# One wide inverse root on GpSimd for both groups of a pair, in block 1

## The chip, the cores and the metric

The kernel runs on one core of a Trainium2 chip. The metric is the device time of one execution in microseconds (us), median of the runs; lower is better. TensorE, VectorE (DVE in the profile), ScalarE (ACT), GpSimd (POOL) and SyncE (SP, which starts plain DMAs) each work off their own list of instructions in order, and wait for each other by semaphores.

## The reference

The model works on x of 8 x 512 tokens with 128 channels (4096 rows) and has four residual steps. Block 1 of the kernel is the first; its norms are those that the change touches.

```
layer_norm(v) = (v - mean) / sqrt(var + 1e-5)            over the 128 channels
step 1:  z   = layer_norm(x)                             norm "x"
         c   = cumprod(cos(z)) within each of 16 heads of 8
         x1  = layer_norm(z + c) * gamma1 + beta1        norm "a"
         q   = cumprod(cos(x1[:, :16]))
         f   = relu(q @ w1.T + b1) @ w2.T + b2
         x   = x + layer_norm(x1 + f) * gamma2 + beta2   norm "s"
step 2:  x   = x + moe(layer_norm(x))                    norm "n"
step 3:  x   = x + attention(layer_norm(x))              random features, 16 heads
step 4:  x   = x + moe(layer_norm(x))
moe:     logits = v @ Wr.T, top 2 of 8 experts, rows sorted by expert,
         gelu(rows @ W1) @ W2, weighted and added back
```

## The kernel before

The rows lie as 32 tiles of 128 rows (partitions) by 128 channels. Four tiles are a group (`GT = 4`), two groups q = 0, 1 a pair, and block 1 goes over four pairs (`NI = 4`). Norms x, a and s are steps of block 1; norm n prepares the input of the first mixture of experts and is done in the same loop, one pair late. After it come routing, the experts, attention with its own norms (line 595, not touched but for the name of an operand), routing and experts again, and the final sum.

`run_pairs` makes each engine call `first_block` for i = -1, 0, then 1 and 2 in a hardware loop, then 3 and 4. `head` is the front part of pair i + 1 (norms x, a), `tail` the rear part of pair i (the small network and norm s), `late` the rest of pair i - 1 (norm n, logits). The order is written out by hand and is the same in all calls.

A norm passes through three engines. VectorE makes statistics of eight tiles (`ln_stats`, lines 857 to 876), and for each group writes the negated mean (line 874) and the variance plus epsilon (line 875), each 128x4, with a semaphore `var_k` that counts one for each group. GpSimd raises the variance to the power -0.5 (`root`, line 493, operand `neg_half`) and multiplies it with the negated mean (line 494), with a semaphore `rstd_k`, one for each group. ScalarE then applies scale and shift tile by tile: eight activations (`normalised`, line 654), the first four after waiting for group 0, the other four for group 1. VectorE goes on with the result: rounding (line 900) after norm x, the product with gamma (line 882) after a and s. After s GpSimd adds the residual (`xn`, line 510).

GpSimd's list in one call is: roots of x, n, a, s, then the two additions of line 510 and two of line 519. ScalarE's list has relu work of the other pair between its norms, and an activation of line 654 waits there for its turn.

Of the kernel before, what the change touches and what calls it, by code (L numbers as in the profile page):

```python
# [20 lines left out]
ALU = mybir.AluOpType  # L21
# [7 lines left out]
P = 128  # L29
GT = 4  # L30
# [8 lines left out]
def nth(i, q, base=0):  # L39

    return i * 2 + (q + 1 + base)
# [53 lines left out]
def build(nc, x_in, fw1, fb1, fw2, fb2, gamma1, beta1, gamma2, beta2, wq, wk, wv, wo, rf, wr, ew1, ew2, out):  # L95
# [27 lines left out]
    with ExitStack() as ctx:  # L123
        def sb(name, shape, dt=F32):
            return ctx.enter_context(nc.sbuf_tensor(name, shape, dt))
# [4 lines left out]
        def sem(name):  # L130
            return ctx.enter_context(nc.semaphore(name))
# [8 lines left out]
        pcol_i = sb("pcol_i", [P, 1], I32)  # L140
        pcol = sb("pcol", [P, 1])
        half_pi = sb("half_pi", [P, 1])
        neg_half = sb("neg_half", [P, GT])
        kv_mask = sb("kv_mask", [P, HPC, DH])
        head_mask = sb("head_mask", [P, H])
        gb = sb("gb", [P, 5, C])
# [20 lines left out]
        def two(name, shape, dt=F32):  # L167
            return [sb(f"{name}{q}", shape, dt) for q in range(2)]
        pairs = [two(f"pair{n}_", [P, 2, GT, C]) for n in range(3)]

        def halves(n):
            return [[pairs[n][q][:, h, :, :] for q in range(2)] for h in range(2)]
        (yt, rt), x1b = halves(1), halves(2)[1]

        norms = {k: {name: two(f"{name}_{k}", shape) for name, shape in (
            ("stats", [P, GT, 6]), ("mv", [P, GT, 2]), ("var", [P, GT]), ("rstd", [P, GT]), ("neg_mean", [P, GT]), ("shift", [P, GT]))}
            for k in "xasn"}
        ct = two("ct", [P, GT, C])
        sm = two("sm", [P, GT, C])
        q_ang = two("q_ang", [P, 2, GT, NQ])  # L180
# [91 lines left out]
        N = {f"{name}_{k}": sem(f"{name}_{k}") for k in "xasn" for name in ("var", "rstd")}  # L272
# [56 lines left out]


        ATT_POOL, ATT_DVE = 6, 30
        A_POOL, A_DVE = 8, 62

        def run_pairs(eng, work, steps=None, marks=0):

# [11 lines left out]
        def pair_tiles(i, d, q):  # L347
            return bass.ds(i * (2 * GT) + (d * 2 * GT + q * GT), GT)
# [102 lines left out]
        def _(pool):  # L451
            g = nc.gpsimd
            step = Steps(pool, pool_steps)
# [33 lines left out]
            def first_block(i, head, tail, late):  # L487
                def root(k, d):

                    n = norms[k]  # L490
                    for q in range(2):
                        pool.wait_ge(N["var_" + k], nth(i, q, 2 * d))
                        step.after(step.mark(g.tensor_tensor(n["rstd"][q][:, :], n["var"][q][:, :], neg_half[:, :], ALU.pow)))
                        g.tensor_tensor(n["shift"][q][:, :], n["neg_mean"][q][:, :], n["rstd"][q][:, :], ALU.mult)\
                            .then_inc(N["rstd_" + k], 1)

                if head:
                    root("x", 1)
                if late:
                    root("n", -1)  # L500
                if head:
                    root("a", 1)
                if tail:
                    root("s", 0)
                    for q in range(2):
                        pool.wait_ge(x2g_ready, nth(i, q))
                        if late:
                            pool.wait_ge(x_kept, nth(i, q, -2))
                            pool.wait_ge(xf_ready, nth(i, q, -2))
                        g.tensor_tensor(xn[q][:, :, :], x1b[q][:, :, :], xb_all[:, pair_tiles(i, 0, q), :], ALU.add).then_inc(xn_ready, 1)  # L510
                if head:
                    if not tail:
                        pool.wait_ge(weights_in, 16 * 14)
                        step.after(step.mark(g.tensor_tensor(gb[:, B2, :], gb[:, B2, :], gb[:, BE1, :], ALU.add)))
                    for q in range(2):
                        pool.wait_ge(x1g_ready, nth(i, q, 2))
                        if tail:
                            pool.wait_ge(xn_ready, nth(i, q))
                        g.tensor_tensor(x1b[q][:, :, :], sm[q][:, :, :], gb[:, B2, :].unsqueeze(1).broadcast_to([P, GT, C]),
                                        ALU.add).then_inc(x1b_ready, 1)  # L520
                if head and not tail:
                    pool.wait_ge(x_loaded[0], 32)
                    pool.wait_ge(x_loaded[1], 16 * (NG - 2))
                    toks = []
                    for b in range(NG):
                        t = slice(b * GT, (b + 1) * GT)
                        toks.append(step.mark(g.tensor_tensor(xb_all[:, t, :], x_all[:, t, :],
                                                              gb[:, BE2, :].unsqueeze(1).broadcast_to([P, GT, C]), ALU.add)))
                    step.after(toks[-1])
# [61 lines left out]
            def inverse_root_of(w, b):  # L591

                _, _, var_w, neg_w, rstd_w, shift_w = ln[w]
                pool.wait_ge(S["var_" + w], b.n())
                tok = step.mark(g.tensor_tensor(rstd_w[:, :], var_w[:, :], neg_half[:, :], ALU.pow))  # L595
                step.after(tok)
                g.tensor_tensor(shift_w[:, :], neg_w[:, :], rstd_w[:, :], ALU.mult).then_inc(S["rstd_" + w], 1)

# [967 lines left out]
```

## Time and profile before

| what | value |
|---|---|
| time, median of 3 runs | 820.81 us (819.29, 820.81, 821.03) |
| span of the profiled execution | 819.4 us, 10932 instructions |
| busy over the span | PE 508.3, PEld 397.7, DVE 472.3, ACT 349.3, POOL 391.0 us |
| busy from 84 to 117 us, the middle pair of block 1 (33 us) | PE 15.61, DVE 28.39, ACT 21.16, POOL 15.03 us |
| mean granted TensorE clock | 0.821 |

The page gives the profiled execution by its span; there is no separate time for it. PE is TensorE's matmuls, PEld its weight loads. Block 1 takes the first 186 us. A row of the timeline is: start, length (both us), engine, line, operation, output<-inputs, shapes, and in brackets how long the engine had been idle and what ended that. "x8" is eight instructions merged into one row. Where rows name L493 and L494, they are the pow and the product of `root`.

### The profile page before, as it was taken

The page shows a single profiled execution, that of the slowest core. Times are in us where ns is not written, and L with a number is a line of the kernel's source. Part 1 is how long each engine was busy: PE and PEld are TensorE (multiplying, and loading weights), DVE is VectorE, ACT ScalarE, POOL GpSimd, SP SyncE. Part 2 cuts the span into 40 slices and gives each one's busy share as a digit, 9 for nine tenths or more (in the row PEclk, how much of TensorE's full clock was granted, in tenths as well). Part 3 has the DMA queues.
Part 4 walks back from the last instruction along what each step waited for, and adds up shares of the span by engine and source line. Part 5 has one row for each costly group of instructions (what it writes and reads, how often), then busy time and mean ns, then how long its engine had stood idle before and what let it go on. Part 6 is the DMA issues. An engine that isn't in the chain of part 4 may idle for free.

```text
span 819.4 us, 10932 instructions
## 1 busy us (share of the span) xinstructions
PE 508.3 (62%) x3482; PEld 397.7 (49%) x3485; DVE 472.3 (58%) x1440; ACT 349.3 (43%) x559; POOL 391.0 (48%) x449
## 2 busy tenths in 40 slices
PE   1061725630579999617889888886234877777730
PEld 1031615520369999514466555453123766666630
DVE  4758888438823434228999999982593222222217
ACT  3143658451123434217788879772120222222212
POOL 3714364333365555175455455210055677777733
PEclk9996757655579999957999999997555999999985
DMA  7000000000024343310011101000001222222129
GB/s 198 0 0 1 26 0 26 26 26 1 6 58 127 104 128 104 95 48 23 21 36 40 29 23 38 14 14 13 13 1 32 68 77 77 77 77 80 53 71 262
DMA packets 55333, 43.31 MB, mean 53 GB/s; under 512 B 6904, under 2 KB 49024, under 8 KB 55296
## 3 DMA queue, kind: packets, MB, share of 16 engines
q1 hardware_dynamic: 47104, 26.06, 11.4%
q0 software_dynamic: 8192, 16.79, 7.2%
q8 instruction: 18, 0.29, 0.2%
q14 instruction: 19, 0.16, 0.1%
HBM read 28.15 MB, written 14.68 MB: 52 GB/s over the span
## 4 chain that ended last, share of the span: by engine, by line
PE 30%; DVE 19%; POOL 18%; issue 17%; ACT 9%; DMA 4%; SPq 2%; POOLq 0%; DVEq 0%; ACTq 0%
PE TB L1334 11%; POOL pair L537 5%; POOL y_dram L544 4%; POOL y_in L588 4%; PE TB L1388 3%; PE F L1325 2%; PE F L1327 2%; PE F L1326 2%; DMA pair<-xf_dram,gather_idx 2%; DVE kfeat L1052 2%; PE TA L1320 2%; ACT pair L654 2%; SPq L440 1%; PE F L1453 1%; PE TA L1501 1%
## 5 line engine op out<-in xcount | busy, mean ns | idle before, releaser
L707 ACT ACTIVATE hid<-F 128x1024 f32<-128x1024 f32 x64 | 65.6, 1025 | 224.9 <-PE F L1327 224.9
L537 POOL DMA_INDIRECT pair<-xf_dram,gather_idx x128 | 122.7, 959 | 63.0 <-issue 32.3
L1334 PE MATMUL TB<-ew,hid 128*128 128x128 f32 x1024 | 128.6, 288 | 0.0
L1334 PEld LDWEIGHTS TB<-ew,hid 128*128 128x128 f32 x1024 | 126.6, 205 | 0.4 <-ACT hid L707 0.4
L849 DVE CAST xt_part<-TA 128x512 fp32r<-128x512 f32 x32 | 22.1, 692 | 130.3 <-PE TA L1320 130.3
L544 POOL DMA_INDIRECT y_dram<-pair,scatter_idx x64 | 62.6, 978 | 28.7 <-issue 18.6
L588 POOL DMA_INDIRECT y_in<-y_dram,y_idx x64 | 64.6, 1009 | 22.9 <-issue 16.5
L1325 PE MATMUL F<-xt_part,ew_part 128*128 128x512 f32 x128 | 55.0, 429 | 3.0 <-DVE xt_part L850 3.0
L1320 PE MATMUL TA<-ident,pair 128*128 128x128 f32 x128 | 23.4, 313 | 50.5 <-DMA pair<-xf_dram,gather_idx 50.5
L1327 PE MATMUL F<-xt_part,ew_part 128*128 128x512 f32 x128 | 51.9, 406 | 0.0
L1326 PE MATMUL F<-xt_part,ew_part 128*128 128x512 f32 x128 | 51.6, 403 | 0.0
L1320 PEld LDWEIGHTS TA<-ident,pair 128*128 128x128 f32 x128 | 16.9, 157 | 58.7 <-DMA pair<-xf_dram,gather_idx 38.0
L1172 DVE TENSOR_SCALAR pair<-F 128x1024 f32<-128x1024 f32 x32 | 38.9, 1215 | 9.9 <-PE F L1453 8.3
L595 POOL TENSOR_TENSOR rstd_a<-var_a,neg_half 128x4 f32<-128x4 f32 x8 | 8.3, 1031 | 75.9 <-DVE var_a L1159 75.9
L1084 DVE COPY pair<-TB 128x512 f32<-128x512 f32 x32 | 22.0, 688 | 31.0 <-PE TB L1334 31.0
L1388 PE MATMUL TB<-qfeat,kfeat 128*128 128x128 bf16 x128 | 21.3, 288 | 28.9 <-DVE kfeat L1056 28.9
L549 POOL TENSOR_TENSOR qfeat<-kfeat,iota_lo 128x1024 bf16<-128x1024 bf16 x8 | 20.7, 2612 | 38.8 <-DVE kfeat L1052 38.8
L1178 DVE TENSOR_TENSOR pair<-F,pair 128x1024 f32<-128x1024 f32 x32 | 38.8, 1212 | 0.4
L1501 PE MATMUL TA<-kfeat,pair 128*32 128x256 f32 x512 | 31.3, 399 | 10.9 <-ACT kfeat L742 9.4
L1344 PE MATMUL TA<-identb,q_split_mem 128*128 128x128 bf16 x32 | 4.1, 310 | 50.3 <-DVE q_split_mem L996 48.9
L1334 PEld LDWEIGHTS TB<-w2t,hid 128*128 128x128 f32 x256 | 32.5, 208 | 1.5 <-issue 1.1
L1334 PE MATMUL TB<-w2t,hid 128*128 128x128 f32 x256 | 31.9, 290 | 0.0
(276 smaller groups left out, 1249.1 us busy)
## 6 DMA issues: line engine op xcount, KB each, us to landing
ew<-in_L_ffn_W SPq DMA_DIRECT2D x32, 256.0 KB, 3.4
xf_dram<-xf SPq DMA_DIRECT2D x16, 256.0 KB, 2.3
y_dram<-pair SPq DMA_DIRECT2D x16, 256.0 KB, 2.5
kfeat<-y_dram SPq DMA_DIRECT2D x16, 256.0 KB, 5.1
x_all<-in_L_attn_a_x SPq DMA_DIRECT2D x8, 256.0 KB, 4.9
pair<-xf_dram,gather_idx POOLq DMA_INDIRECT x128, 2.5
out_dram<-x_all SPq DMA_DIRECT2D x8, 256.0 KB, 4.2
y_in<-y_dram,y_idx POOLq DMA_INDIRECT x64, 2.6
```

The costliest lines, as they stand in the source:

```text
L537: g.indirect_dma_start(gathered[s][:, t, :], None, xf_dram[:, :], bass.IndirectOffsetOnAxis(gather_idx[s][:, t:t + 1], 0))\
L544: g.indirect_dma_start(y_dram[:, :], bass.IndirectOffsetOnAxis(scatter_idx[s][:, t:t + 1], 0), expert_out[s][:, t, :], None).then_inc(scat ...
L588: g.indirect_dma_start(y_in[b.q][:, s, t, :], None, y_dram[:, :], bass.IndirectOffsetOnAxis(y_idx[b.q][:, s, t:t + 1], 0)).then_inc(y_gath ...
L707: a(hid[s][:, 2 * half:2 * half + 2, :], F[:, 2 * half:2 * half + 2, :], ACT.Gelu).then_inc(eh_ready, 1)
L1172: return MARK(v.tensor_scalar(dst, src, ROUND, ROUND, ALU.add, ALU.subtract))
L1320: ins = tr(dst[:, t * P:(t + 1) * P], src(t), ident[:, :])
L1325: mm(dst, w[0], x[0], start=True, stop=False)
L1326: mm(dst, w[1], x[0], start=False, stop=False)
L1327: return mm(dst, w[0], x[1], start=False, stop=True)
L1334: ins = mm(dst[:, t * P:(t + 1) * P], hidden(c, t), w(c), start=(t == 0 and c == 0), stop=(t == GT - 1 and c == 3))
L1388: ins = mm(TB[1][:, 0:2 * NHI], lo_hot[:, s, :], hi_hot[:, s, :, :].rearrange("p k c -> p (k c)"), start=(s == 0), stop=(s == NTS - 1))
L1501: ins = mm(H_A[j * VW:(j + 1) * VW, a * 2 * P:(a + 1) * 2 * P].rearrange("p (s c) -> p s c", s=2), vk[b.q][:, a, t, j * VW:(j + 1) * VW], ...
```

## The change

The variances, inverse roots, negated means and shifts of the two groups now lie side by side in one tile of 128x8 for each norm (`wide`); group q's names are views of four columns, which VectorE, ScalarE and the attention step use as before. `root` waits for the variance of group 1, and makes one pow and one product over eight columns, and raises `rstd_k` by two. `neg_half` has eight columns. A_POOL is the number of marked pows in a loop turn of GpSimd, four instead of eight.

```diff
-        neg_half = sb("neg_half", [P, GT])
+        neg_half = sb("neg_half", [P, 2 * GT])
...
-        norms = {k: {name: two(f"{name}_{k}", shape) for name, shape in (
-            ("stats", [P, GT, 6]), ("mv", [P, GT, 2]), ("var", [P, GT]), ("rstd", [P, GT]), ("neg_mean", [P, GT]), ("shift", [P, GT]))}
-            for k in "xasn"}
+        norms = {k: {name: two(f"{name}_{k}", shape) for name, shape in (("stats", [P, GT, 6]), ("mv", [P, GT, 2]))}
+                 for k in "xasn"}
+        wide = {k: {name: sb(f"{name}_{k}", [P, 2 * GT]) for name in ("var", "rstd", "neg_mean", "shift")} for k in "xasn"}
+        for k in "xasn":
+            for name, both in wide[k].items():
+                norms[k][name] = [both[:, q * GT:(q + 1) * GT] for q in range(2)]
...
-        A_POOL, A_DVE = 8, 62
+        A_POOL, A_DVE = 4, 62
...
-                    n = norms[k]
-                    for q in range(2):
-                        pool.wait_ge(N["var_" + k], nth(i, q, 2 * d))
-                        step.after(step.mark(g.tensor_tensor(n["rstd"][q][:, :], n["var"][q][:, :], neg_half[:, :], ALU.pow)))
-                        g.tensor_tensor(n["shift"][q][:, :], n["neg_mean"][q][:, :], n["rstd"][q][:, :], ALU.mult)\
-                            .then_inc(N["rstd_" + k], 1)
+                    n = wide[k]
+                    pool.wait_ge(N["var_" + k], nth(i, 1, 2 * d))
+                    step.after(step.mark(g.tensor_tensor(n["rstd"][:, :], n["var"][:, :], neg_half[:, :], ALU.pow)))
+                    g.tensor_tensor(n["shift"][:, :], n["neg_mean"][:, :], n["rstd"][:, :], ALU.mult).then_inc(N["rstd_" + k], 2)
...
-                tok = step.mark(g.tensor_tensor(rstd_w[:, :], var_w[:, :], neg_half[:, :], ALU.pow))
+                tok = step.mark(g.tensor_tensor(rstd_w[:, :], var_w[:, :], neg_half[:, 0:GT], ALU.pow))
```

GpSimd's list before, in the loop over pairs, norms a and s (`rstd_a` and `shift_a` are inverse root and shift of norm a, `pool_steps` counts GpSimd's own marked instructions):

```order
71 L493 TENSOR_TENSOR rstd_a<-var_a,neg_half 128x4 [waits var_a]
72 L92 REGISTER_ALU
73 L494 TENSOR_TENSOR shift_a<-neg_mean_a,rstd_a 128x4 [waits pool_steps]
74 L493 TENSOR_TENSOR rstd_a<-var_a,neg_half 128x4 [waits var_a]
75 L92 REGISTER_ALU
76 L494 TENSOR_TENSOR shift_a<-neg_mean_a,rstd_a 128x4 [waits pool_steps]
77 L492 REGISTER_ALU
78 L493 TENSOR_TENSOR rstd_s<-var_s,neg_half 128x4 [waits var_s]
```

GpSimd's list now, at the same place:

```order
53 L495 TENSOR_TENSOR rstd_a<-var_a,neg_half 128x8 [waits var_a]
54 L92 REGISTER_ALU
55 L496 TENSOR_TENSOR shift_a<-neg_mean_a,rstd_a 128x8 [waits pool_steps]
56 L494 REGISTER_ALU
57 L495 TENSOR_TENSOR rstd_s<-var_s,neg_half 128x8 [waits var_s]
```

The second pow and the second product are gone, and the remaining ones are eight columns wide; the lists of the other four engines are the same as before, apart from line numbers.

GpSimd's list before at norms x and n, in the same loop:

```order
61 L493 TENSOR_TENSOR rstd_x<-var_x,neg_half 128x4 [waits var_x]
62 L92 REGISTER_ALU
63 L494 TENSOR_TENSOR shift_x<-neg_mean_x,rstd_x 128x4 [waits pool_steps]
64 L492 REGISTER_ALU
65 L493 TENSOR_TENSOR rstd_n<-var_n,neg_half 128x4 [waits var_n]
```

And now:

```order
47 L495 TENSOR_TENSOR rstd_x<-var_x,neg_half 128x8 [waits var_x]
48 L92 ISA
49 L496 TENSOR_TENSOR shift_x<-neg_mean_x,rstd_x 128x8 [waits pool_steps]
50 L495 TENSOR_TENSOR rstd_n<-var_n,neg_half 128x8 [waits var_n]
51 L92 REGISTER_ALU
```

The root of n follows one root of x instead of two; nothing passes anything else.

## Rows read from the trace of the kernel before

**Rows 1.** The stretch from 186 us on: PE, PEld, DVE, ACT, POOL busy, PEclk, DMA.

```profile
186.00:820.00 634.00, 436.37 (x3050) 341.53 (x3050) 347.68 (x862) 260.03 (x372) 317.13 (x328) 0.84 0.21 58
```

**Rows 2.** Waits of ScalarE, 0 to 186 us: total us, times, longest.

```profile
ACT sm L654 <- POOL shift_a L494: 21.2, 4, 8.1
...
ACT pair L654 <- POOL shift_s L494: 6.2, 4, 3.0
...
ACT xf L654 <- POOL shift_n L494: 6.2, 1, 6.2
```

**Rows 3.** GpSimd: ns min/median/max; last two, groups: busy us, mean ns, idle.

```profile
L493 POOL TENSOR_TENSOR rstd_a<-var_a,neg_half x8: 1006/1006/1008, 24.5 to 135.5; 128x4 f32<-128x4 f32 x8
...
L494 POOL TENSOR_TENSOR shift_a<-neg_mean_a,rstd_a x8: 198/198/200, 25.6 to 136.6; 128x4 f32<-128x4 f32 x8
...
L493 POOL TENSOR_TENSOR rstd_s<-var_s,neg_half 128x4 f32<-128x4 f32 x8 | 9.6, 1202 | 15.2 <-DVE var_s L875 15.2
...
L584 POOL COPY y_idx<-posi 128x8 int32 x4 | 0.8, 188 | 0.2
```

**Rows 4.** Timeline, norm a of pair 2: start us, us, [idle before].

```profile
101.28 0.16 DVE L875 TENSOR_SCALAR var_a<-mv_a 128x4 f32<-128x4 f32 x1
...
101.43 0.17 DVE L875 TENSOR_SCALAR var_a<-mv_a 128x4 f32<-128x4 f32 x1
...
101.52 1.01 POOL L493 TENSOR_TENSOR rstd_a<-var_a,neg_half 128x4 f32<-128x4 f32 x1 [9.60 <-DVE var_a L875]
...
102.61 0.20 POOL L494 TENSOR_TENSOR shift_a<-neg_mean_a,rstd_a 128x4 f32<-128x4 f32 x1
...
102.84 3.19 ACT L654 ACTIVATE sm<-sm,shift_a,rstd_a 128x128 f32<-128x128 f32 x8 [2.66 <-POOL shift_a L494]
```

**Rows 5.** Timeline, norm s of pair 1 and what follows.

```profile
105.19 0.69 DVE L882 TENSOR_TENSOR sm<-sm,gb 128x512 f32<-128x512 f32 x1
...
105.21 1.53 POOL L493 TENSOR_TENSOR rstd_s<-var_s,neg_half 128x4 f32<-128x4 f32 x1 [1.17 <-DVE var_s L875]
...
106.06 0.69 DVE L882 TENSOR_TENSOR sm<-sm,gb 128x512 f32<-128x512 f32 x1 [0.18 <-ACT sm L654]
...
107.11 3.19 ACT L654 ACTIVATE pair<-pair,shift_s,rstd_s 128x128 f32<-128x128 f32 x8 [1.09 <-POOL shift_s L494]
...
108.79 0.69 DVE L882 TENSOR_TENSOR pair<-pair,gb 128x512 f32<-128x512 f32 x1
...
109.68 1.26 POOL L510 TENSOR_TENSOR xn<-pair,kfeat 128x512 f32<-128x512 f32 x1 [1.36 <-DVE pair L882]
...
110.33 1.16 DVE L882 TENSOR_TENSOR pair<-pair,gb 128x512 f32<-128x512 f32 x1 [0.85 <-ACT pair L654]
```

**Rows 6.** Timeline, norm x of pairs 1, 2, 3: first shift, then ScalarE.

```profile
54.91 0.20 POOL L494 TENSOR_TENSOR shift_x<-neg_mean_x,rstd_x 128x4 f32<-128x4 f32 x1
...
55.71 3.18 ACT L654 ACTIVATE pair<-x_all,shift_x,rstd_x 128x128 f32<-128x128 f32 x8
...
87.95 0.20 POOL L494 TENSOR_TENSOR shift_x<-neg_mean_x,rstd_x 128x4 f32<-128x4 f32 x1
...
88.53 3.18 ACT L654 ACTIVATE pair<-x_all,shift_x,rstd_x 128x128 f32 x8
...
120.91 0.20 POOL L494 TENSOR_TENSOR shift_x<-neg_mean_x,rstd_x 128x4 f32<-128x4 f32 x1
...
121.26 3.18 ACT L654 ACTIVATE pair<-x_all,shift_x,rstd_x 128x128 f32 x8
```

**Rows 7.** Timeline, norm x of pair 0 and the first rounding.

```profile
10.20 3.18 ACT L654 ACTIVATE pair<-x_all,shift_x,rstd_x 128x128 f32<-128x128 f32 x8
...
14.42 0.75 DVE L900 TENSOR_SCALAR pair<-pair 128x512 f32<-128x512 f32 x2
```

**Rows 8.** Timeline, norm n: last shift and its use.

```profile
91.72 0.20 POOL L494 TENSOR_TENSOR shift_n<-neg_mean_n,rstd_n 128x4 f32<-128x4 f32 x1
...
95.01 3.17 ACT L654 ACTIVATE xf<-xn,shift_n,rstd_n 128x128 f32<-128x128 f32 x8
```

## The prediction

> **What bounds the kernel now.** The change touches only block 1, so I first asked how much of the span is out of its reach. The windows show that from 186 us on 634 of the 819.4 us pass in routing, experts and attention [rows 1]. Nothing there changes, except that it starts earlier or later: the last norm of block 1 feeds the logits of the last groups, and routing needs them all. So what block 1 loses or gains on its own chain comes out at the end one for one.
>
> Inside block 1 no engine is full; the work of a pair is one long relay DVE, GpSimd, ScalarE, DVE. The waits of ScalarE tell where GpSimd's roots are in that relay [rows 2]: ScalarE waits four times for the shifts of norm a (21.2 us), four times for those of s (6.2 us) and once for those of n (6.2 us). These totals are not what the roots cost, as most of such a wait is DVE's work ahead of the root. They say at which norms a later root makes ScalarE later. Norm x shows no wait in pairs 1 to 3, and n none in pairs 0 to 2, so there I looked for slack in the timeline.
>
> The timeline of norm a shows one root in full [rows 4]. DVE writes the variances of group 0 at 101.28 and of group 1 at 101.43. The first pow starts at 101.52 and takes 1.01 us, its shift runs at 102.61, and ScalarE starts at 102.84, 0.03 us after the shift's end at 102.81. Then come eight activations in one unbroken piece of 3.19 us, four for each group, about 1.6 us a group. GpSimd's second pow and shift end 1.23 us after the first. ScalarE therefore never waits for group 1's root: it lies wholly beside ScalarE's work on group 0. This is the point on which the forecast rests.
>
> **The change part by part.** Two pows and two products become one of each, in all 16 norms (x, a, s, n of 4 pairs).
>
> Removed: 16 pows of 1.01 us and 16 products of 0.20 us [rows 3]. These are the second of each norm, and the unbroken 3.18 or 3.19 us of ScalarE says that none of them was on the path. Their removal is worth nothing where GpSimd waits for DVE next. GpSimd's sum of work is no limit either.
>
> Moved: the pow now waits for the variance of group 1, which comes 101.43 - 101.28 = 0.15 us later [rows 4]. Behind this wait stand, in GpSimd's order, only the shift and the next norm's pow; what waits for them is ScalarE. ScalarE's order is unchanged.
>
> Grown: the product goes from 4 to 8 columns. A copy of 128x8 takes 188 ns, a product of 128x4 198 ns and a sum of 128x512 1.26 us [rows 3, 5], so a column costs (1260 - 198) / 508 = 2 ns, and the product grows by 0.01 us.
>
> The pow of 128x8 is the unknown; the trace holds none. From below: if the pow's surplus over a product, 1006 - 198 = 808 ns, belongs to the instruction, it takes 1.01 us as now. From above: if the whole 1006 ns belonged to the four columns, it takes 2.01 us. Between these, only the surplus may go with the columns: 198 + 2 x 808 = 1814 ns. I take 1.81 us. Copies, sums and products of few columns all run in 0.2 us, so the surplus is made by the arithmetic of pow, and it is most natural that this is done anew for each column: 202 ns each. The rows do not prove it.
>
> The Trainium skill bears on this (GPSIMD Engine Reference, section Performance versus the Vector engine): GpSimd works elements off in a software loop, about 2.6 cycles each for a two-input operation. The 2 ns per column above agree. The rule speaks against the change: with pow inside such a loop the width is paid for and the sum is the 7.2 us below, while with the surplus per instruction it would be 0.5 to 1.0 us.
>
> A norm on the path then comes later by 0.15 + 0.81 + 0.01 = 0.97 us. Norm by norm:
>
> - x of pair 0: ScalarE's eight activations end at 13.38, and DVE begins rounding only at 14.42, held by other work [rows 7]. 0.97 us go beside that: 0.
> - x of pairs 1 to 3: the shift ends and, 0.03 us later, ScalarE could start; it starts at 55.71, 88.53 and 121.26, since it is busy with a relu. The slack is 55.71 - 55.14 = 0.57, 88.53 - 88.18 = 0.35 and 121.26 - 121.14 = 0.12 us [rows 6]. It eats part of the delay: 0.40 + 0.62 + 0.85 = 1.87 us. If that cover were gone it would be 2.91 us.
> - a of pair 0: nothing else feeds ScalarE or DVE, so 0.97 us.
> - a of pairs 1 to 3: DVE is occupied with the statistics of s meanwhile, but the second product with gamma at 106.06 had waited 0.18 us for ScalarE [rows 5], so it moves by 0.97 us. It is the other branch of the same fork as s, and the two are counted once, below.
> - s of pairs 0 to 2: pow takes 1.53 us instead of 1.01, as it starts 0.02 us after a DVE product with two operands in SBUF [rows 5]. Three of the eight are so: (9.6 - 8 x 1.01) / 0.52 = 3 [rows 3], those of pairs 0 to 2. Starting 0.15 us later, pow would lose that much less of the 0.52 us, so the shift is later by 0.97 - 0.15 = 0.82 us, and ScalarE (waiting at 107.11) with it. If instead DVE's product slips behind the pow, the whole 0.52 us goes: 0.45 us. The branch through a bounds it from above at 0.97. I take 0.82 each: 2.46 us. Both branches meet in the product at 108.79, and from there it goes by the addition at 109.68 to the product at 110.33, so one of the two being early does not help [rows 5].
> - s of pair 3 and n of pair 3: bare waits, 0.97 each: 1.94 us.
> - n of pairs 0 to 2: in pair 0 the last shift ends at 91.92, and ScalarE turns to it at 95.01 [rows 8]. Over 3 us hide it: 0.
>
> Sum: 1.87 + 0.97 + 2.46 + 1.94 = 7.24 us, 0.9%. The profiled span of 819.4 us becomes 826.6; the page gives the span alone, and the three timed runs lie from 819.29 to 821.03, so what lies around it is under 2 us. On the median of 820.8 us that is 828.0 us.
>
> **The rivals.**
>
> *The price is per instruction (not slower).* If the 128x8 pow costs 1.02 us, only the 0.15 us wait and 0.01 us stay: 0.16 us at a of pair 0, s and n of pair 3, which is 0.48; up to 0.16 at each s of pairs 0 to 2, where the stall shortens instead; x keeps its slack but for 0.04 us. Together 0.5 to 1.0 us: 821.3 to 821.8 us, not to be told from no change. For it speaks only that the pow's time is so steady, 1006 to 1008 ns at norm a [rows 3]; against it, that no other operation of GpSimd in block 1 has such a fixed part. It decides from where the wide pow exceeds the narrow by less than 0.16 us: the sum is about 0.7 plus six times the excess plus three times what passes x's slack, and 1.6 us (0.2%) is reached there.
>
> *In between.* Pow shares some of its work between columns: 1.2 to 1.5 us wide. By the same sum 2 to 5 us, 823 to 826 us. Nothing in the rows points to it.
>
> *Faster.* The second pow and product read SBUF beside DVE's work, and the pow of s shows that the two engines hold each other up for 0.52 us [rows 5]. If a cheap wide pow leaves DVE's two-operand products freer, or lands ahead of the product at 105.19, three stalls of 0.52 us less the 0.5 of waits give 1.1 us, and with some more freed on DVE perhaps 2: 819 us. It needs the pow per instruction as well as a start 0.17 us earlier than the variance of group 1 allows, so it is weak.
>
> *The change does nothing.* GpSimd's order has one wide pow in each place, so this is out.
>
> **How the numbers follow.** Price per column 0.64, in between 0.10, per instruction 0.21, faster 0.05. What a measurement of this kernel can tell from no change is about 0.2%, 1.6 us: slower 0.75, same 0.21, faster 0.04. The predicted time is that of the likeliest, 828.0 us. With the price per column the range is 825.5 (the stalls gone, 1.1 us less, and x covered better) to 830 (2.01 us wide, nine exposed norms at 0.2 more). It has to reach down to the rival per instruction, which holds a fifth: 821.0 to 830.0 us.
>
> **What would show it.** The row of the pow at norm a: 1.81 us wide, or 1.01. ScalarE's start after the end of group 0's variance: 1.40 us now (101.44 to 102.84), 2.37 by the forecast. Norm x would show ScalarE waiting for the shift of x in pairs 1 to 3. The longest pow of norm s tells whether the stall stayed. The stretch after routing begins should keep its 634 us. Wrong would be: a wide pow near 1.0 us, or a wide one with block 1 no longer than before, which would mean that DVE's branch hid it.

## The result, and the profile after

The changed kernel took 830.18 us (median of four runs, 829.3 to 830.72) against 820.92 us in the same comparison: a ratio of 1.0108 with a 95% interval of 1.0092 to 1.0124, so 7.6 to 10.2 us slower. A second comparison gave 828.26 against 821.23 us, 1.0086 (1.0072 to 1.0101), 5.9 to 8.3 us. The forecast was 7.2 us more and 828.0 us; the first median lies just above the forecast's upper end, 830.0. The profiled span went from 819.4 to 828.8 us.

Busy time of the engines over the span, from the page after:

```profile
PE 508.0 (61%) x3485; PEld 397.7 (48%) x3485; DVE 472.3 (57%) x1440; ACT 349.6 (42%) x559; POOL 382.8 (46%) x417
```

GpSimd lost 8 us of work (391.0 before) and 32 instructions, and the kernel became slower: its busy time was no limit.

The new pow (L495) and product (L496) of `root`, minimum, median and maximum in ns:

```profile
L495 POOL TENSOR_TENSOR rstd_x<-var_x,neg_half x4: 1646/1647/1676, 7.6 to 124.4; 128x8 f32<-128x8 f32 x4
L495 POOL TENSOR_TENSOR rstd_a<-var_a,neg_half x4: 1636/1637/1641, 25.6 to 139.7; 128x8 f32<-128x8 f32 x4
L495 POOL TENSOR_TENSOR rstd_s<-var_s,neg_half x4: 1635/1636/2122, 75.0 to 171.9; 128x8 f32<-128x8 f32 x4
L495 POOL TENSOR_TENSOR rstd_n<-var_n,neg_half x4: 1647/1657/1880, 92.9 to 182.2; 128x8 f32<-128x8 f32 x4
```

```profile
L496 POOL TENSOR_TENSOR shift_a<-neg_mean_a,rstd_a x4: 201/202/203, 27.4 to 141.5; 128x8 f32<-128x8 f32 x4
L496 POOL TENSOR_TENSOR shift_s<-neg_mean_s,rstd_s x4: 201/360/526, 77.6 to 173.7; 128x8 f32<-128x8 f32 x4
```

The wide pow takes 1637 ns at norm a where the narrow one took 1006 [rows 3]. It is neither one price per instruction nor 1814 ns: four columns more cost 631 ns. The product of norm a stayed at 0.20 us.

Norm a of pair 2 in the timeline after (start, length in us; the same place as [rows 4]):

```profile
105.13 0.16 DVE L876 TENSOR_SCALAR var_a<-mv_a 128x4 f32<-128x4 f32 x1
...
105.28 0.16 DVE L876 TENSOR_SCALAR var_a<-mv_a 128x4 f32<-128x4 f32 x1
105.35 1.28 DVE L930 TENSOR_TENSOR pair<-TB,pair 128x512 f32<-128x512 f32 x2
...
105.52 1.64 POOL L495 TENSOR_TENSOR rstd_a<-var_a,neg_half 128x8 f32<-128x8 f32 x1 [10.62 <-DVE var_a L876]
...
107.30 0.20 POOL L496 TENSOR_TENSOR shift_a<-neg_mean_a,rstd_a 128x8 f32<-128x8 f32 x1
107.54 3.18 ACT L655 ACTIVATE sm<-sm,shift_a,rstd_a 128x128 f32<-128x128 f32 x8 [3.49 <-POOL shift_a L496]
```

From the start of group 0's variance to ScalarE's start are 107.54 - 105.13 = 2.41 us; before, 102.84 - 101.28 = 1.56. (From the variance's end, which is how the forecast counted, it is 2.25 instead of 1.40; the forecast said 2.37.) So a root that is waited for is 0.85 us later: 0.15 for group 1's variance, 0.63 for the pow, and 0.06 or 0.07 more between the pow's end and the product's start (0.14 us against 0.08).

What ScalarE waited for in block 1, after (total us, times, longest):

```profile
ACT sm L655 <- POOL shift_a L496: 24.5, 4, 8.9
...
ACT xf L655 <- POOL shift_n L496: 7.1, 1, 7.1
ACT pair L655 <- POOL shift_s L496: 6.9, 4, 3.8
...
ACT pair L655 <- POOL shift_x L496: 2.1, 3, 0.8
```

Against [rows 2], the waits for the shifts of a went from 21.2 to 24.5 us, for n from 6.2 to 7.1 and for s from 6.2 only to 6.9, as ScalarE comes from norm a later too. Norm x, which had no such wait in pairs 1 to 3, now has three: 2.1 us. That row is the sign the forecast named.

The table follows one landmark, the start of group 1's variance of each norm, from one to the next. Each profile gives a row of differences of starts; "routing" is the start of the first reduction of the logits. Two profiles are of the kernel before, two of the changed kernel, one is of the changed kernel with its tiles where they were (see the experiments). Extra is the changed kernel's over the one before.

| stretch | what it holds | before, twice | changed, twice, old places | extra | forecast |
|---|---|---|---|---|---|
| weights in use to var_a, pair 0 | x of pair 0 | 11.94, 11.92 | 11.92, 11.93, 11.92 | 0 | 0 |
| to var_x, pair 1 | a of pair 0 | 29.21, 29.22 | 30.07, 29.77, 30.06 | 0.6 to 0.9 | 0.97 |
| to var_a, pair 1 | x of pair 1 | 15.25, 15.25 | 15.54, 15.54, 15.55 | 0.29 | 0.40 |
| var_s of pair 0 to var_x of pair 2 | s of pair 0 | 14.09, 14.09 | 15.29, 15.17, 15.18 | 1.1 to 1.2 | 0.82 |
| to var_a, pair 2 | x of pair 2 | 14.67, 14.68 | 15.26, 15.27, 15.28 | 0.60 | 0.62 |
| var_s of pair 1 to var_x of pair 3 | s of pair 1 | 14.61, 14.62 | 15.21, 15.21, 15.22 | 0.60 | 0.82 |
| to var_a, pair 3 | x of pair 3 | 14.42, 14.45 | 15.27, 15.27, 15.27 | 0.84 | 0.85 |
| var_s to var_n, pair 2 | s of pair 2 | 14.13, 14.14 | 14.86, 14.86, 14.86 | 0.72 | 0.82 |
| var_n of pair 2 to var_s of pair 3 | the small network on TensorE | 14.15, 14.41 | 13.68, 13.23, 13.77 | -1.2 to -0.4 | 0 |
| var_s to var_n, pair 3 | s of pair 3 | 9.41, 9.43 | 10.26, 10.27, 10.26 | 0.84 | 0.97 |
| var_n of pair 3 to routing | n of pair 3 | 10.04, 10.04 | 10.89, 10.89, 10.89 | 0.85 | 0.97 |

The stretches from var_a to var_s (a of pairs 1 to 3 up to the fork) are 3.75 or 3.76 us at pair 1 and 3.68 or 3.69 us at pairs 2 and 3, in all five. Most of the rows that hold a root repeat to 0.02 us, far better than a whole run does.

Two of the rows do not repeat when the other kernels with two narrow roots a norm are looked at. The stretch of x at pair 1 is 15.25 us in some of them and 14.69 in others (`widths` and `delay`, below), so the loss there is 0.29 us against the first kind and 0.85 against the second. ScalarE's relu ahead of norm x makes the difference: it starts after 0.64 us of waiting for TensorE in the kernel before, and after 0.21 us in `widths` (first row: before; second: `widths`).

```profile
53.88 1.94 ACT L661 ACTIVATE hid<-F 128x1024 f32<-128x1024 f32 x2 [0.64 <-PE F L1351]
```

```profile
53.82 1.94 ACT L667 ACTIVATE hid<-F 128x1024 f32<-128x1024 f32 x2 [0.21 <-PE F L1357]
```

Group 1's variance starts at 53.66 us in the first and at 54.24 in the second, so the later relu is what gave norm x its slack. Why TensorE has two timings there I did not trace. The stretch of s at pair 1 is 14.61 us here and 14.50 in most of the others, so its loss is 0.6 or 0.7 us. The sum of the table's rows with a root is 6.8 us with the upper values; block 1 as a whole, from the weights' use to routing, went from 173.06 and 173.36 to 179.36, 178.55 and 179.37 us, which is 5.9 us on the mean, since the stretch on TensorE gave something back.

### The profile page after: what moved, and what is told of

The parts are those of the page before. It is cut to its first block, busy times and chain, and to the rows that moved or that the text cites. A ratio compares the mean times of both kernels' runs of the same rounds, so it can differ in the third digit from the quotient of the medians.

```text
span 828.8 us, 10911 instructions
## 1 busy us (share of the span) xinstructions
PE 508.0 (61%) x3485; PEld 397.7 (48%) x3485; DVE 472.3 (57%) x1440; ACT 349.6 (42%) x559; POOL 382.8 (46%) x417
## 3 DMA queue, kind: packets, MB, share of 16 engines
HBM read 28.15 MB, written 14.68 MB: 52 GB/s over the span
## 4 chain that ended last, share of the span: by engine, by line
PE 28%; DVE 21%; POOL 19%; issue 18%; ACT 7%; DMA 4%; SPq 1%; POOLq 0%; DVEq 0%; ACTq 0%
PE TB L1335 11%; POOL pair L538 5%; POOL y_dram L545 5%; POOL y_in L589 4%; PE TB L1389 3%; PE F L1326 2%; PE F L1327 2%; PE F L1328 2%; DVE kfeat L1053 2%; PE TA L1321 2%; DMA pair<-xf_dram,gather_idx 2%; ACT pair L655 2%; PE F L1454 1%; DVE pair L1179 1%; ACT ct L726 1%
## 5 line engine op out<-in xcount | busy, mean ns | idle before, releaser
L1454 PE MATMUL F<-ew_part,xt_part 128*128 128x512 f32 x96 | 28.7, 438 | 5.8 <-ACT xt_part L719 5.8
```

## The experiments

Kernels measured together share their runs of the kernel before. Most single runs lie within about 2 us of their kernel's median (the farthest is 4.6 us off), so the profiles decide on tenths and the ratios only on microseconds.

**The kernel before, again.** No edit.

> The kernel before, unchanged, run as a kernel of its own: what two profiles of one program differ by, and where. Theory (the stretches outside block 1 drift by a microsecond or two from one execution to the next): the median within 0.15% of the other, but single stretches of the profile, the arrival of the weights near 12.5 us among them, move by 0.5 to 1.5 us. Rival (the profile repeats to 0.1 us, so all that changed after routing is due to the change): the weights are used at 12.51 us and routing begins at 185.57 us again, both to 0.1 us.

Measured: ratio 1.0004 (0.9989 to 1.0019). Weights in use at 12.83 instead of 12.51 us, routing at 186.19 instead of 185.57, and 634.6 us from there to the end instead of 633.8. So whole stretches move by tenths to a microsecond between executions of one program; most of the small ones of the table do not.

**The pow's price alone.**

```diff
                 if head:
                     root("x", 1)
+                if head and not tail:
+                    c0 = 0
+                    for n_cols in (1, 2, 4, 6, 8, 12, 16):
+                        step.after(step.mark(g.tensor_tensor(kfeat[1][:, 0, 0, c0:c0 + n_cols], first_bonus[:, 4, 0:n_cols],
+                                                             neg_half[:, 0:n_cols], ALU.pow)))
+                        c0 += n_cols
```

(`neg_half` has 16 columns here.)

> Seven extra pows of 1, 2, 4, 6, 8, 12 and 16 columns on GpSimd alone, in its idle time between norms x and a of pair 0. Theory (a fixed part of about 0.38 us and 0.158 us a column, from 1.006 us at 4 and 1.637 us at 8): 0.53, 0.69, 1.01, 1.32, 1.64, 2.27 and 2.90 us, together about 10.4 us, within the idle time of 14 us, so the span stays. Rival (work in blocks of 4 columns): 1.01, 1.01, 1.01, 1.64, 1.64, 2.27, 2.90 us.

The groups of GpSimd in that stretch (busy us, mean ns of one, idle before):

```profile
L502 POOL TENSOR_TENSOR kfeat<-first_bonus,neg_half 128x16 f32<-128x16 f32 x1 | 2.9, 2901 | 0.1
L502 POOL TENSOR_TENSOR kfeat<-first_bonus,neg_half 128x12 f32<-128x12 f32 x1 | 2.6, 2606 | 0.1
L502 POOL TENSOR_TENSOR kfeat<-first_bonus,neg_half 128x8 f32<-128x8 f32 x1 | 1.8, 1834 | 0.1
L502 POOL TENSOR_TENSOR kfeat<-first_bonus,neg_half 128x6 f32<-128x6 f32 x1 | 1.3, 1322 | 0.1
...
L502 POOL TENSOR_TENSOR kfeat<-first_bonus,neg_half 128x4 f32<-128x4 f32 x1 | 1.0, 1006 | 0.1
L502 POOL TENSOR_TENSOR kfeat<-first_bonus,neg_half 128x2 f32<-128x2 f32 x1 | 0.7, 702 | 0.1
L502 POOL TENSOR_TENSOR kfeat<-first_bonus,neg_half 128x1 f32<-128x1 f32 x1 | 0.5, 547 | 0.0
```

Each width ran once: 547, 702, 1006, 1322 and 2901 ns for 1, 2, 4, 6 and 16 columns lie on 0.38 us + 0.158 us a column to 10 ns. The pows of 8 and 12 columns are 0.19 and 0.33 us over the line. VectorE had work of two operands beside them, but it also had fourteen small products (128x64) beside the pow of 16 columns, which lies on the line, so this run does not show what held the two. The changed kernel's pow of 8 columns lies on the line with 1.64 us. One and two columns cost less than four, so blocks of four columns are out, and so is a price per instruction. The pow has a fixed part of 0.38 us, about twice what a whole narrow product takes (0.20 us), and a price for each column.

**The added wait alone.**

```diff
-                        pool.wait_ge(N["var_" + k], nth(i, q, 2 * d))
+                        pool.wait_ge(N["var_" + k], nth(i, 1, 2 * d))
```

> Narrow pows as before, but the first of each norm also waits for group 1's variance: the added wait alone. Theory (each of nine exposed norms comes 0.15 us later, less where x has slack or the pow of s stalls anyway): 0.5 to 1.0 us slower, 821.4 to 821.9 us, no change by the measurement. Rival (the wait was the larger part of the loss, since it sets off other collisions): over 2 us slower.

Measured: ratio 1.0011 (0.9997 to 1.0025), +0.9 us with an interval of -0.2 to 2.1. Norms a and s of the middle pair:

```profile
101.08 0.16 DVE L875 TENSOR_SCALAR var_a<-mv_a 128x4 f32<-128x4 f32 x1
...
101.32 1.01 POOL L493 TENSOR_TENSOR rstd_a<-var_a,neg_half 128x4 f32<-128x4 f32 x1 [9.41 <-DVE var_a L875]
...
102.64 3.18 ACT L654 ACTIVATE sm<-sm,shift_a,rstd_a 128x128 f32<-128x128 f32 x8 [2.79 <-POOL shift_a L494]
...
105.01 1.38 POOL L493 TENSOR_TENSOR rstd_s<-var_s,neg_half 128x4 f32<-128x4 f32 x1 [1.16 <-DVE var_s L875]
```

At norm a the pow starts 0.24 us after group 1's variance does instead of 0.09 (101.52 - 101.43, [rows 4]): the 0.15 us are there. At norm s the pow takes 1.38 us, not 1.53: started later it stalls less, and ScalarE's start is only 0.02 us later, as forecast. By the landmarks, though, the stretches of s still grow by 0.16 and 0.15 us at pairs 1 and 2: GpSimd's addition (line 510), which follows VectorE's product, starts 0.34 us after that product's end instead of 0.20. I did not trace what holds it. The wait is the small part of the loss; the width is the large one.

**Group 1's pow taken out.** Group 1's pow becomes a sum of two constants, so the kernel leaves out group 1's inverse roots. From routing on it still has 3050 matmuls, as before.

```diff
-                        step.after(step.mark(g.tensor_tensor(n["rstd"][q][:, :], n["var"][q][:, :], neg_half[:, :], ALU.pow)))
+                        if q == 1:
+                            step.after(step.mark(g.tensor_tensor(n["rstd"][q][:, :], neg_half[:, :], neg_half[:, :], ALU.add)))
+                        else:
+                            step.after(step.mark(g.tensor_tensor(n["rstd"][q][:, :], n["var"][q][:, :], neg_half[:, :], ALU.pow)))
```

> In block 1 group 1's pow is a sum of two constants (0.2 us instead of 1.0), so group 1's norms are left out of the computation. Theory (group 1's root lies wholly beside ScalarE's work on group 0, so removing it is worth nothing): within 0.2%, 820 to 822 us. Rival (it holds back something, by GpSimd's order or the shared port): 2 us faster or more.

Measured: ratio 1.0005 (0.9993 to 1.0016), no change. The middle pair, GpSimd's replaced pow and ScalarE at norms a and s:

```profile
102.98 0.20 POOL L494 TENSOR_TENSOR rstd_a<-neg_half 128x4 f32<-128x4 f32 x1
...
103.06 3.19 ACT L657 ACTIVATE sm<-sm,shift_a,rstd_a 128x128 f32<-128x128 f32 x8 [2.66 <-POOL shift_a L497]
...
107.34 3.18 ACT L657 ACTIVATE pair<-pair,shift_s,rstd_s 128x128 f32<-128x128 f32 x8 [1.09 <-POOL shift_s L497]
```

The replaced pow takes 0.20 us, and ScalarE's work is again whole, 3.19 and 3.18 us, after waits of 2.66 and 1.09 us, the same as in [rows 4, 5]. The 16 pows that the change removes were worth nothing.

**Group 0's pow taken out.** The same edit with `q == 0`; group 0's inverse roots are left out, and the 3050 matmuls stay.

> In block 1 group 0's pow is a sum of two constants, 0.8 us shorter, so group 0's norms are left out. It prices the exposed pow. Theory (a of pair 0, s of pairs 0 and 3, n of pair 3 gain 0.8 us each; s of pairs 1 and 2 only 0.3 us, since VectorE is then late itself; x nothing, since ScalarE is busy with relu): 3.8 us faster, 817 us. Rival (making a root earlier is worth as much as making it later costs, nine times 0.8): 7 us faster, 813.6 us.

Measured: ratio 0.9968 (0.9955 to 0.9981), 1.6 to 3.7 us faster; in the profile block 1 took 168.9 us from the weights' use to routing, 4.0 less than the mean of four profiles with narrow roots (172.5 to 173.4: the kernel before twice, `widths` and the added wait alone). At the middle pair:

```profile
100.98 3.18 ACT L657 ACTIVATE sm<-sm,shift_a,rstd_a 128x128 f32<-128x128 f32 x8 [1.85 <-POOL shift_a L497]
...
104.16 0.72 POOL L494 TENSOR_TENSOR rstd_s<-neg_half 128x4 f32<-128x4 f32 x1 [1.98 <-DVE var_s L878]
...
105.52 3.19 ACT L657 ACTIVATE pair<-pair,shift_s,rstd_s 128x128 f32<-128x128 f32 x8 [1.35 <-POOL shift_s L497]
```

At norm s the replaced pow is 0.72 us long, as it stalls like the pow did. By the landmarks of the table the gain is 0.8 us each at a of pair 0, s and n of pair 3, 0.5, 0.65 and 0.5 at s of pairs 0 to 2, and 0, 0 and 0.1 at x: 4.2 us, near the 3.8 expected and not the 7 us of the rival. (Expected were 0.8 at s of pair 0 and 0.3 at pairs 1 and 2, so the parts fit less well than the sum.) The timed gain lies below both, and in this profile the stretch from routing on is 635.7 us, 1.8 longer than in the kernel before; more on that below. A root that comes earlier gains at fewer places than a root that comes later loses, because at the others (x above all, where ScalarE is busy with relu) something else is then late.

**Block 1 delayed by a known amount.**

```diff
+                        if k == "n" and not head and not tail and q == 0:
+                            for c in range(6):
+                                step.after(step.mark(g.tensor_tensor(kfeat[1][:, 0, 0, c * 8:c * 8 + 4], first_bonus[:, 4, 0:4],
+                                                                     neg_half[:, 0:4], ALU.pow)))
```

> The kernel before with six extra pows of 128x4 on GpSimd ahead of the root of norm n in the last pair: routing begins about 6 x 1.09 = 6.5 us later, nothing else changes. Theory (what block 1 loses comes out one for one): +6.5 us, 827.4 us. Rival (a later start of routing costs about 2 us more in experts and attention, as the profile of the changed kernel shows after 192.8 us): +8.5 us, 829.4 us.

Measured: ratio 1.0094 (1.0074 to 1.0113), 6.1 to 9.3 us slower. In the profile var_n of pair 3 to routing takes 16.55 us instead of 10.04, which is the 6.5 us. Routing begins at 191.95 us, within 0.1 us of where the changed kernel with its tiles in the old places has it, and the rest takes 634.35 us, as with no delay (633.8 and 634.6). In the profile the delay came out one for one; the timed interval holds 6.5 us and cannot exclude 8.5.

**The changed kernel, again.** No edit.

> The changed kernel, unchanged, run again. In its first profile block 1 gave 6.3 us (7.24 us to the start of routing, 0.94 of them from the weights' later arrival) and the rest 2.2 us. Theory (the loss is block 1's, and the 2.2 us is the drift between executions, 633.2 to 634.6 us in four profiles of kernels with the old code behind block 1): routing begins 6.5 us later than before once the arrival of the weights is taken off, the stretch from there is again within 633 to 635 us, and the time is 6.5 to 7.5 us over before. Rival (the changed kernel pays some 2 us more after block 1): the stretch is again 636 us and the time 9 us over before.

Measured: 1.0086 (1.0072 to 1.0101), 7.0 us between the medians. Neither theory came out whole: the time agrees with the first, but the weights are again in use late (13.47 us), and the rest is again long (635.6 us). The wide tiles change one thing beside the roots: they take 512 bytes a partition less, and the tiles behind them move. The next two runs separate the two.

**Narrow roots in the new tiles.** The changed kernel, but `root` works by group again:

```diff
+                    if k not in "":
+                        n = norms[k]
+                        for q in range(2):
+                            pool.wait_ge(N["var_" + k], nth(i, q, 2 * d))
...
+                        return
                     n = wide[k]
```

The condition is true for all four norms, so the wide code behind it never runs.

> The tiles of the changed kernel (wide ones, which take 512 bytes a partition less, so every tile behind them lies 512 bytes lower), but the two narrow roots a norm of before. The three profiles with the wide tiles so far had the weights in use at 13.38 to 13.47 us (others 12.51 to 13.06) and 635.4 to 636.0 us from routing on (others mostly 632.5 to 634.6). Theory (the move of the tiles costs this): 13.4 us, 635.5 us, and a time 1.5 to 2.5 us over before. Rival (chance): 12.5 to 13.1 us, 632.5 to 634.6 us, and the time of before.

Measured: ratio 1.0002 (0.9986 to 1.0018); weights in use at 13.30 us, routing at 186.29, the rest 633.4 us. The theory is half right: the weights come late, the rest does not, and the time is not changed.

**Wide roots, tiles in the old places.**

```diff
+        pad = sb("pad", [P, 128])
```

> The changed kernel with a pad of 512 bytes behind the wide tiles, so that every other tile lies where it did before. Theory (layout): the weights in use at 12.5 to 13.1 us, 633 to 634.6 us from routing on, and 6 to 6.5 us over before, 827 us. Rival (chance, or a cost of the wide roots behind block 1): like the changed kernel, 8 us over before, 829 us.

Measured: ratio 1.0105 (1.0080 to 1.0130), 830.21 against 821.55 us; weights in use at 12.55 us, routing at 191.92, the rest 635.1 us. The first use of the weights in the kernel before, in the changed one and in this one:

```profile
12.51 0.21 DVE L802 COPY hid<-rf_nat 32x128 f32<-32x128 f32 x1 [4.97 <-DMA w_nat<-in_L_attn_a_b]
```

```profile
13.45 0.22 DVE L803 COPY hid<-rf_nat 32x128 f32<-32x128 f32 x1 [5.90 <-DMA w_nat<-in_L_attn_a_b]
```

```profile
12.55 0.21 DVE L804 COPY hid<-rf_nat 32x128 f32<-32x128 f32 x1 [5.00 <-DMA w_nat<-in_L_attn_a_b]
```

The move of the tiles by 512 bytes a partition delays the weights by some 0.7 us: 13.30 to 13.47 us in all six profiles with the new places, 12.51 to 12.85 us in the six with the old ones (and 13.03 and 13.06 in the two with a `neg_half` of 16 columns, which moves the tiles behind it by 32 bytes). But it is not the reason of the loss: with the places restored the kernel is as slow as the changed one. The loss is the wide roots'.

**Wide roots for x alone, and for a and s alone.** In both, the norms left out have narrow roots, in the new tiles.

```diff
+                    if k not in "x":
...
```

The second has `"as"` in this place.

> The changed kernel's tiles, wide root for norm x alone. Theory (a root later by 0.15 + 0.63 + 0.06 = 0.85 us, less the slack of 0.57, 0.35 and 0.12 us): 0.3 + 0.5 + 0.7 = 1.5 us in block 1 over narrow roots in the same tiles. Rival (x is covered by ScalarE's relu): 0. Rival (no slack left): 2.5 us.

> The changed kernel's tiles, wide roots for norms a and s alone. Theory: 0.85 us at a of pair 0 and s of pair 3, 0.6 to 1.2 us at s of pairs 0 to 2: 4.2 us in block 1 over narrow roots in the same tiles; with the 1.5 us of x and 0.85 us of n in pair 3 this makes the 6.5 us of all together. Rival (the norms are not additive, as a branch that is late anyway takes the delay in): 3 us or less.

Measured: x 1.0020 (1.0004 to 1.0036), a and s 1.0047 (1.0031 to 1.0063), or 1.6 (0.3 to 3.0) and 3.9 (2.5 to 5.2) us. In the profiles x alone costs 0.30, 0.59 and 0.84 us at pairs 1, 2, 3, which is 1.7, and 0 in the other stretches with a root; a and s alone give 0.85 at a of pair 0, 0.73, 0.6 and 0.6 at s of pairs 0 to 2 and 0.84 at s of pair 3. Each loss sits at its own norm; elsewhere the profiles differ by what narrow roots show too: the stretch on TensorE is 1.0 us shorter in wide x and 0.7 us in the other, and x of pair 1 takes 14.70 us with wide a and s, the shorter of its two timings. Against that shorter timing, wide x costs 0.85 us at pair 1, not 0.30. Together with n of pair 3 the timed values make 1.6 + 3.9 + 0.85 = 6.4 us; the changed kernel has 7 to 9 between its medians.

**Three parts, cut where ScalarE needs them.**

```diff
+        PARTS = ((0, 3), (3, 5), (5, 8))
...
+                    for u, (c0, c1) in enumerate(PARTS):
+                        pool.wait_ge(N["var_" + k], nth(i, (c1 > GT) + 0, 2 * d))
+                        step.after(step.mark(g.tensor_tensor(n["rstd"][:, c0:c1], n["var"][:, c0:c1], neg_half[:, c0:c1], ALU.pow)))
+                        g.tensor_tensor(n["shift"][:, c0:c1], n["neg_mean"][:, c0:c1], n["rstd"][:, c0:c1], ALU.mult).then_inc(N["rstd_" + k], 1)
```

> The wide tiles, but three pows and products a norm, over columns 0 to 2, 3 and 4, and 5 to 7; ScalarE waits at each part. By 0.376 + 0.158 us a column the first part is ready 0.16 us earlier than four columns, the second part 2.05 us and the third 3.13 us after the start, when ScalarE turns to them at 2.38 and 3.18. Theory: 0.16 us earlier at some six norms, 0.5 to 1.0 us faster, too little to measure. Rival (more waits of ScalarE and more instructions of GpSimd cost more than that): 1 us slower or more.

Measured: ratio 0.9998 (0.9986 to 1.0010), the same. ScalarE at norms a of pair 1 and s of pair 0:

```profile
70.89 3.28 ACT L659 ACTIVATE sm<-sm,shift_a,rstd_a 128x128 f32<-128x128 f32 x8 [7.92 <-POOL shift_a L498]
75.25 2.03 ACT L659 ACTIVATE pair<-pair,shift_s,rstd_s 128x128 f32<-128x128 f32 x5 [1.08 <-POOL shift_s L498]
77.71 1.26 ACT L659 ACTIVATE pair<-pair,shift_s,rstd_s 128x128 f32<-128x128 f32 x3 [0.43 <-POOL shift_s L498]
```

At a the eight activations are nearly whole (3.28 us); at s the third part is 0.43 us late, and that eats the gain: its product is held up beside VectorE's product of two operands, as GpSimd's row at 77.08 shows.

```profile
76.93 0.69 DVE L887 TENSOR_TENSOR pair<-pair,gb 128x512 f32<-128x512 f32 x1 [0.79 <-ACT pair L659]
77.08 0.59 POOL L498 TENSOR_TENSOR shift_s<-neg_mean_s,rstd_s 128x3 f32<-128x3 f32 x1
```

It takes 0.59 us instead of 0.20. ScalarE also waits for each of the three parts (not shown in the cut above). No version that computes all the roots was faster than the kernel before.

## Why the prediction came out as it did

- **The ground it rests on held.** Group 1's root is off the path: its pow taken out changes nothing, and the changed kernel's removal of 16 pows brought nothing back.
- **The price of the pow was mis-sized.** The forecast split 1006 ns into a product's 198 and 202 a column, which makes 1.81 us; measured are 0.38 fixed and 0.158 a column, 1.64 us. The wait (0.15) and the product (4 ns more) were as forecast, and the gap between pow and product grew by 0.06, which was not in the sum: a norm that is waited for is 0.85 us later, not 0.97.
- **The slack of norm x was read rightly, but at pair 1 it belonged to the execution.** Against the kernel before, x costs 0.29, 0.60 and 0.84 us; the forecast had 0.40, 0.62 and 0.85, and 0 at pair 0. With 0.85 for 0.97 the forecast's own subtraction gives 0.28, 0.50 and 0.73. The other 0.1 us at pairs 2 and 3 lies ahead of ScalarE: it starts 0.16 us after the product's end there (at pair 2, 92.41 after 92.25), and 0.04 at norm a. The 0.57 us of slack at pair 1 came from the late relu; where that is early, the slack is gone and x of pair 1 costs 0.85 us. Agreement with the forecast at this place is luck in part.
- **Norm s went by another way than forecast, at two places.** The forecast had one stall of 0.52 us that shrinks. In pair 0 the pow is held up and the product starts late; in the changed kernel (start, length, idle before):

```profile
74.91 0.69 DVE L883 TENSOR_TENSOR sm<-sm,gb 128x512 f32<-128x512 f32 x1
74.98 2.12 POOL L495 TENSOR_TENSOR rstd_s<-var_s,neg_half 128x8 f32<-128x8 f32 x1 [1.78 <-DVE var_s L876]
...
77.62 0.20 POOL L496 TENSOR_TENSOR shift_s<-neg_mean_s,rstd_s 128x8 f32<-128x8 f32 x1 [0.52 <-POOL rstd_s L495]
...
77.86 3.19 ACT L655 ACTIVATE pair<-pair,shift_s,rstd_s 128x128 f32<-128x128 f32 x8 [1.44 <-POOL shift_s L496]
```

  The pow stalls 0.48 us (2.12 against 1.64), then 0.52 us pass before the product, against 0.14 at norm a. From the variance of group 1 (74.73) to ScalarE are 3.13 us against 1.93 before: 1.20 us, not 0.82. In pair 1:

```profile
109.20 1.64 POOL L495 TENSOR_TENSOR rstd_s<-var_s,neg_half 128x8 f32<-128x8 f32 x1 [1.70 <-DVE var_s L876]
109.21 0.73 DVE L883 TENSOR_TENSOR sm<-sm,gb 128x512 f32<-128x512 f32 x1
110.75 0.69 DVE L883 TENSOR_TENSOR sm<-sm,gb 128x512 f32<-128x512 f32 x1 [0.81 <-ACT sm L655]
110.98 0.53 POOL L496 TENSOR_TENSOR shift_s<-neg_mean_s,rstd_s 128x8 f32<-128x8 f32 x1
...
111.54 3.19 ACT L655 ACTIVATE pair<-pair,shift_s,rstd_s 128x128 f32<-128x128 f32 x8 [0.82 <-POOL shift_s L496]
```

  The pow runs in 1.64 us, ahead of VectorE, and the product is held up instead (0.53 us against 0.26), beside VectorE's product at 110.75: 0.59 us later, not 0.82. This was the forecast's other case, with the stall only half gone. Pair 2 has the same 0.58 us up to ScalarE, and its stretch grows by 0.72: here too GpSimd's addition starts 0.34 us after VectorE's product instead of 0.20. The three s together: 2.4 to 2.5 us, 2.46 forecast, by luck of opposite misses.
- **"Nothing there changes" did not hold for the stretch from routing on.** "One for one" held in the profile of the delay: routing began 6.5 us later and the rest kept its length, 634.35 us. But in the three profiles with all roots wide the rest takes 636.0, 635.6 and 635.1 us, and in six profiles of kernels with two narrow roots a norm and the whole computation 633.2 to 634.6. On the mean that is 1.7 us that the forecast put at nothing. With block 1's 5.9 us it makes 7.6; the medians differ by 7.0 to 9.3 us.

So the size agreed partly by luck: block 1 lost 5.9 us instead of 7.2, and the rest, which was to lose nothing, lost 1.7. The rival with a price per instruction is out by the widths; the one in between had the right idea of the pow (part of its work is shared), but its bracket of 1.2 to 1.5 us lay under the measured 1.64; and nothing became faster.

**Open** is why the rest is longer. The traces show where: in attention and just behind it, TensorE's granted clock falls at other times. The table has the mean granted clock, in shares of 2.4 GHz, of four stretches, counted in us from the start of routing.

| profiles | 185 to 214 | 214 to 227 | 239 to 280 | 339 to 360 | whole rest, us |
|---|---|---|---|---|---|
| before twice, widths, added wait, group 1's pow out, delay, narrow roots in new tiles, wide x | 0.86 to 0.88 | 1.00 | 1.00 | 1.00 | 632.5 to 634.6 |
| changed, changed in the old places, group 0's pow out | 1.00 | 1.00 | 0.96 | 0.92 | 635.1 to 636.0 |
| changed again, three parts, wide a and s | 1.00 | 0.89 to 0.95 | 1.00 | 1.00 | 635.4 to 636.3 |

The first stretch in the kernel before and in the changed one (columns as in [rows 1]):

```profile
370.57:399.57 29.00, 23.45 (x159) 14.18 (x157) 24.30 (x45) 22.84 (x37) 16.20 (x17) 0.86 0.09 26
```

```profile
377.81:406.81 29.00, 21.19 (x160) 13.58 (x161) 25.63 (x47) 23.74 (x40) 16.87 (x18) 1.00 0.10 26
```

In the second group the work around each of the two later falls takes 1.2 to 1.3 us longer than in the kernel before, in the third the work around its fall 1.5 to 1.6 us; in the first stretch the second group had gained 1.6 us on it, the third 0.3 to 0.5. The 14 profiles divide without an exception: every rest above 635 us has a later fall, and none below has. What decides it is not shown. It is not the tiles' places (narrow roots in the new places: 633.4 us), nor the later start of routing (the delay: 634.35 us), and it does not follow the roots: the kernel with group 0's pow left out has a later fall with narrow roots, and wide x has none. Five of the six profiles with some root wide or in three parts have it, against one of eight with narrow roots, so a part played by the change is not excluded.

Of the Trainium skill, two rules can now be set beside the numbers. It says (GPSIMD Engine Reference, section Performance versus the Vector engine) that GpSimd works off elements in a loop, one after the other; the widths agree that each column is paid for, for pow with 0.158 us. And it says (the same page, Key points) that GpSimd shares its SBUF interfaces with VectorE and contends with VectorE's instructions that read two operands from SBUF; the stalls of the pow at norm s, 0.52 us before and 0.48 in the changed kernel beside such a product of 0.69 us, agree, and the pow at norm a, beside a VectorE sum with one operand (`TB`) in PSUM, keeps its 1.64 us. The pow of 16 columns, which kept its time beside fourteen small VectorE products, does not show such a stall.

## What to carry to other kernels

Joining small instructions pays where each has a large fixed part; measure two widths before joining, as one width cannot tell the fixed part from the price per column. When the next engine works through the pieces in order, what counts is when its first piece is ready: a piece that is made while the consumer is busy is already free, and joining it to the first makes the first late. A chain of small differences between landmarks (mostly 0.02 us apart in two executions) tells what a change does at each place, where the total of a run moves by a microsecond or more on its own. Take the landmarks of several unchanged executions first: one of these stretches had two lengths, 0.56 us apart, and both profiles of the kernel before showed the same one.

## What the runs showed of the hardware that I had not expected

- GpSimd's pow in float32 is linear in the columns from 1 to 16: 0.38 us + 0.158 us each where nothing held it, beside 0.2 us for a product of 4 or 8 columns.
- The last pair's work on TensorE is not of fixed length. Granted clock in the stretch from var_n of pair 2 to var_s of pair 3 (columns: stretch, length, then busy us and instructions of PE, PEld, DVE, ACT, POOL, then the granted clock, DMA share and GB/s) in the kernel before, the changed one and the one with wide x:

```profile
151.97:166.12 14.15, 13.49 (x94) 11.33 (x92) 3.85 (x25) 9.02 (x16) 2.37 (x4) 0.83 0.12 38
137.84:151.97 14.13, 1.75 (x10) 1.21 (x12) 12.62 (x56) 5.70 (x16) 8.02 (x8) 0.50 0.00 0
```

```profile
157.98:171.66 13.68, 13.02 (x94) 10.87 (x92) 3.85 (x25) 9.01 (x16) 1.85 (x2) 0.86 0.13 40
```

```profile
154.50:167.70 13.20, 12.54 (x94) 10.40 (x92) 3.84 (x24) 9.01 (x16) 2.37 (x4) 0.90 0.13 41
```

  Ahead of it TensorE stands at 0.50, the lower level of 1.2 GHz, and is hardly busy. The mean of 0.83, 0.86 or 0.90 goes with 14.15, 13.68 and 13.20 us: with the same 94 matmuls the stretch differs by up to a microsecond, and the higher the mean clock, the shorter it is. The same holds for the falls of the clock from attention on, above, which part the 14 profiles into rests below 634.7 and above 635.0 us.
- The tiles behind the wide ones moved by 512 bytes a partition, with nothing else changed, delayed the use of the first weights from 12.55 us to 13.45 and 13.47 us. The kernels with narrow roots agree (12.5 to 12.9 us against 13.30). The total did not show it.
